# Eight weight buffers and eight gather buffers instead of four in the expert tiles of a six-layer kernel

## The edit

The number of gather buffers (NX) and of weight buffers (NC) becomes eight; store buffers (NY) stay at four. The four extra weight buffers lie in `held1`. To make room, the small tiles `xT2`, `sg2`, `h2` and `hT2` move into `e[1]` and `f[1]`, with their sizes and their count of two unchanged. The extra weight buffers signal on semaphores of the first layer's loads, so the waits carry an offset. Waits of later layers on reused semaphores get the matching totals.

```diff
@@ -37,7 +37,9 @@
 NT = TOP0 * T // P + E0 - 1
 CW = C * 2 * I0 + D
 XC = D + E0
-NX = 4
+NX = 8
+NY = 4
+NC = 8
 ROUND = 12582912.0
 KR = 100
 KM = 102
...
@@ -220,11 +222,14 @@
             nonlocal at_
             out = [held[:, at_ + u * width:at_ + (u + 1) * width] for u in range(n)]
             at_ += n * width
...
             return out
 
-        xg, yst = hold(NX, XC), hold(NX, D)
-        xT2, sg2, h2, hT2 = hold(2, D), hold(2, I0), hold(2, I0), hold(2, P)
+        xg, yst = hold(NX, XC), hold(NY, D)
+        xT2, sg2, h2 = ([e[1][:, at_ + u * w:at_ + (u + 1) * w] for u in range(2)]
+                        for at_, w in ((0, D), (2 * D, I0), (2 * D + 2 * I0, I0)))
+        hT2 = [f[1][:, u * P:(u + 1) * P] for u in range(2)]
+        cw = [w[:, 0:CW] for w in wraw] + [held1[:, u * CW:(u + 1) * CW] for u in range(NC - NW)]
         picked, wcol = hold(2, E0), hold(1, NX)[0]
         top_slot, tile_f, lane_f, tile_x = hold(4, E0)
         endc = hold(1, 1)[0]
...
@@ -242,7 +247,9 @@
                  "in_tile": 9, "hot": 10, "experts": 11, "expert_columns": 12}
         TABLES = TABLE["expert_columns"] + B + 1
         SUMS = {"counts": 1, "slots": 2, "ends": 3, "experts": 4}
-        USED = [16 * len(range(k, NT, NX)) for k in range(NX)]
+        GATHERED = [16 * len(range(k, NT, NX)) for k in range(NX)]
+        STORED = [16 * len(range(k, NT, NY)) for k in range(NY)]
+        WEIGHED = [16 * len(range(k, NT, NC)) for k in range(NC)]
         token_rows = nc.dram_tensor("token_rows", [T, XC], F32).ap()
         slot_rows = nc.dram_tensor("slot_rows", [NT * P, D], F32).ap()
 
...
@@ -281,6 +288,16 @@
         def loaded(eng, layer):
 
             eng.wait_ge(S(f"{layer}_loaded"), 16 * len(loads[layer]))
+
+        def weights_sem(i):
+
+            k = i % NC
+            return S(f"m_w{k}") if k < NW else S(f"A{k - NW}_loaded")
+
+        def weights_before(i):
+
+            k = i % NC
+            return 0 if k < NW else 16 * len(loads[f"A{k - NW}"])
 
         def settle(eng):
 
...
@@ -394,23 +411,23 @@
             def tile_weights(i):
 
                 expert = sp.value_load(eidx[0:1, i:i + 1], min_val=0, max_val=E0 - 1)
-                if i >= NW:
-                    sp.wait_ge(S("S_down"), i - NW + 1)
+                if i >= NC:
+                    sp.wait_ge(S("S_down"), i - NC + 1)
                     settle(sp)
-                sp.dma_start(wraw[i % NW][:, 0:CW], a["C_w"][bass.ds(expert, 1)].rearrange("o p n -> p (o n)"))\
-                  .then_inc(S(f"m_w{i % NW}"), 16)
+                sp.dma_start(cw[i % NC], a["C_w"][bass.ds(expert, 1)].rearrange("o p n -> p (o n)"))\
+                  .then_inc(weights_sem(i), 16)
 
             def tile_rows(i):
 
                 sp.wait_ge(S("S_y"), i + 1)
                 settle(sp)
-                sp.dma_start(slot_rows[i * P:(i + 1) * P, :], yst[i % NX]).then_inc(S(f"m_t{i % NX}"), 16)
-
-            for i in range(NW):
+                sp.dma_start(slot_rows[i * P:(i + 1) * P, :], yst[i % NY]).then_inc(S(f"m_t{i % NY}"), 16)
+
+            for i in range(NC):
                 tile_weights(i)
             for i in range(NT):
-                if i + NW < NT:
-                    tile_weights(i + NW)
+                if i + NC < NT:
+                    tile_weights(i + NC)
                 tile_rows(i)
                 if i == 8:
                     for M in ("D", "E"):
...
@@ -1187,13 +1204,13 @@
 
             def gate_up(i):
 
-                pe.wait_ge(S(f"m_w{i % NW}"), 16 * (i // NW + 1))
+                pe.wait_ge(weights_sem(i), 16 * (i // NC + 1) + weights_before(i))
                 pe.wait_ge(S("S_xt"), i + 1)
                 if i >= 2:
                     pe.wait_ge(S("S_h"), i - 1)
                 for c in range(C):
                     mm = pe.matmul(ps[:, 2 + i % 2, 0:2 * I0], xT2[i % 2][:, c * P:(c + 1) * P],
-                                   wraw[i % NW][:, c * 2 * I0:(c + 1) * 2 * I0], start=(c == 0), stop=(c == C - 1))
+                                   cw[i % NC][:, c * 2 * I0:(c + 1) * 2 * I0], start=(c == 0), stop=(c == C - 1))
                 mm.then_inc(S("S_gu"), 1)
 
             def h_T(i):
...
@@ -1208,7 +1225,7 @@
                 pe.wait_ge(S("S_ht"), i + 1)
                 if i >= 2:
                     pe.wait_ge(S("S_y"), i - 1)
-                pe.matmul(ps[:, 6 + i % 2, 0:D], hT2[i % 2][0:I0, :], wraw[i % NW][0:I0, C * 2 * I0:CW], start=True,
+                pe.matmul(ps[:, 6 + i % 2, 0:D], hT2[i % 2][0:I0, :], cw[i % NC][0:I0, C * 2 * I0:CW], start=True,
                           stop=True).then_inc(S("S_down"), 1)
 
             x_T(0)
...
@@ -1639,9 +1656,9 @@
             def y_copy(i):
 
                 act.wait_ge(S("S_down"), i + 1)
-                if i >= NX:
-                    act.wait_ge(S(f"m_t{i % NX}"), 16 * (i // NX))
-                act.activation(yst[i % NX], ps[:, 6 + i % 2, 0:D], ACT.Copy).then_inc(S("S_y"), 1)
+                if i >= NY:
+                    act.wait_ge(S(f"m_t{i % NY}"), 16 * (i // NY))
+                act.activation(yst[i % NY], ps[:, 6 + i % 2, 0:D], ACT.Copy).then_inc(S("S_y"), 1)
 
             act_exponentials(act, "B", 1)
             x_copy(0)
...
```

More of the change, by code:

```diff
@@ L222, in hold @@
             at_ += n * width
-            assert at_ <= held.shape[1]
+            assert at_ <= held.shape[1], at_
             return out
-        xg, yst = hold(NX, XC), hold(NX, D)
-        xT2, sg2, h2, hT2 = hold(2, D), hold(2, I0), hold(2, I0), hold(2, P)
+        xg, yst = hold(NX, XC), hold(NY, D)
[3 more added lines that the diff above has]
+        cw = [w[:, 0:CW] for w in wraw] + [held1[:, u * CW:(u + 1) * CW] for u in range(NC - NW)]
         picked, wcol = hold(2, E0), hold(1, NX)[0]
@@ L1914, in expert_sums @@
             t = fin[b % 2]
-            dve.wait_ge(S(f"S_x{b % 2}"), USED[b % 2] + 16 * TOP0 * (b // 2 + 1))
+            dve.wait_ge(S(f"S_x{b % 2}"), GATHERED[b % 2] + 16 * TOP0 * (b // 2 + 1))
             then(dve.tensor_tensor(t[:, 0:4 * D], t[:, 0:4 * D], t[:, 4 * D:8 * D], ALU.add), 1)
@@ L2232, in step @@
                     if t == 0 and not first(j):
-                        dve.wait_ge(S(f"m_t{k}"), (j * 16 + USED[k]))
+                        dve.wait_ge(S(f"m_t{k}"), (j * 16 + STORED[k]))
                 elif t == 0:
-                    dve.wait_ge(S(f"m_t{k}"), (j * 16 + 16 + USED[k]))
+                    dve.wait_ge(S(f"m_t{k}"), (j * 16 + 16 + STORED[k]))
                 dve.tensor_tensor(a2[t], a1[t], wbc[k][:, t * HALF:(t + 1) * HALF], ALU.mult)\
@@ L2389, in pool_split @@
         def pool_split(pool, L, x, u, k, j):
-            pool.wait_ge(S(f"m_w{k}"), (j * 16 + 16 + USED[k]))
+            pool.wait_ge(S(f"m_w{k}"), (j * 16 + 16 + WEIGHED[k]))
             settle(pool)
@@ L2456, in pool_sparse @@
             for k in range(NX):
-                pool.wait_ge(S(f"S_x{k}"), USED[k])
+                pool.wait_ge(S(f"S_x{k}"), GATHERED[k])
             pool_biases(pool)
-            for k in range(NX):
-                pool.wait_ge(S(f"m_t{k}"), USED[k])
+            for k in range(NY):
+                pool.wait_ge(S(f"m_t{k}"), STORED[k])
             settle(pool)
@@ L2463, in pool_sparse @@
                 token_slots(b)
-            pool.wait_ge(S("S_x0"), USED[0] + 16 * TOP0 * 3)
+            pool.wait_ge(S("S_x0"), GATHERED[0] + 16 * TOP0 * 3)
             pool_roots(pool, "C", 0)
@@ L2467, in pool_sparse @@
                 token_slots(b)
-            pool.wait_ge(S("S_x1"), USED[1] + 16 * TOP0 * 4)
+            pool.wait_ge(S("S_x1"), GATHERED[1] + 16 * TOP0 * 4)
             pool_roots(pool, "C", 1)
```

## The program it belongs to

```python
# _L0_ffn_ref: x (T=1024, 256), E=64 experts, I=96, K=8
probs = jax.nn.softmax((x @ gate_weight.T).astype(jnp.float32), axis=-1)
routing_weights, selected_experts = lax.top_k(probs, K)
routing_weights = routing_weights / routing_weights.sum(axis=-1, keepdims=True)
combine = zeros((T, E)).at[arange(T)[:, None], selected_experts].add(routing_weights)
for e in range(E):
    gate, up = jnp.split(x @ gate_up_weights[e], 2, axis=-1)
    final = final + combine[:, e:e + 1] * ((jax.nn.silu(gate) * up) @ down_weights[e])
```

## Baseline

| what | value |
|---|---|
| median of three runs | 1098.8 us (1096.12 to 1101.08) |
| the profiled execution's own time | 1097.69 us |
| span of its trace | 1095.9 us |
| mean granted TensorE clock, share of full | 0.926 |
| PE busy | 829.9 us, 76% |
| DVE / ACT / POOL busy | 544.7 / 435.0 / 324.4 us |
| DMA over the span | 121.05 MB, 110 GB/s |

### One profiled run, no edit

The page is one execution under the profiler, slowest core; times in us unless marked ns, Lnnn a source line. Parts: engine busy times, 40 slices in busy tenths (PEclk is TensorE's granted clock), DMA queues, the critical chain, the costliest instruction groups (busy, mean ns, idle before and its releaser), DMA issues. The chain is left out here.

```text
span 1095.9 us, 19301 instructions
## 1 busy us (share of the span) xinstructions
PE 829.9 (76%) x5734; PEld 633.4 (58%) x5734; DVE 544.7 (50%) x1870; ACT 435.0 (40%) x1033; POOL 324.4 (30%) x505
## 2 busy tenths in 40 slices
PE   6999997662665565766655805689999998999994
PEld 5788884351544454544444402356778786688883
DVE  3776786921222222222223124767888884555555
ACT  4778772031333233333222102123477775432231
POOL 1121222041233333233223476632100103344340
PEclk9999998887899999899888956889999999999997
DMA  6000000169688878788777332201111112375501
GB/s 222 2 2 2 2 21 30 49 175 255 188 226 221 228 214 223 209 230 223 188 182 173 110 105 77 68 6 27 41 31 38 34 25 74 62 166 120 112 20 39
DMA packets 73033, 121.05 MB, mean 110 GB/s; under 512 B 15337, under 2 KB 43797, under 8 KB 72798
## 3 DMA queue, kind: packets, MB, share of 16 engines
q1 hardware_dynamic: 63482, 90.46, 29.8%
q0 software_dynamic: 9456, 29.44, 11.4%
HBM read 95.51 MB, written 19.57 MB: 105 GB/s over the span
## 5 line engine op out<-in xcount | busy, mean ns | idle before, releaser
L1195 PE MATMUL ps<-wraw,held 128*128 128x192 f32 x508 | 127.1, 377 | 153.8 <-DMA wraw<-in_C_w 153.7
L2437 POOL DMA_INDIRECT held<-token_rows,f x127 | 120.3, 948 | 294.0 <-DVE held L1878 172.5
L1195 PEld LDWEIGHTS ps<-wraw,held 128*128 128x128 f32 x508 | 88.7, 209 | 181.7 <-DMA wraw<-in_C_w 181.5
L1895 DVE COPY held<-ps 96x128 f32<-96x128 f32 x127 | 36.5, 288 | 290.0 <-PE ps L1204 290.0
L1637 ACT ACTIVATE held<-ps 128x96 f32<-128x96 f32 x127 | 31.9, 251 | 222.4 <-PE ps L1195 222.4
L1142 PE MATMUL ps<-shared 128*128 128x512 f32 x408 | 100.3, 395 | 0.0
L2297 POOL TENSOR_SCALAR newton<-agg 128x1 f32<-128x1 f32 x32 | 7.1, 223 | 290.5 <-DVE agg L1710 290.4
L1142 PEld LDWEIGHTS ps<-shared 128*128 128x128 f32 x408 | 77.1, 190 | 17.8 <-issue 1.5
L1211 PE MATMUL ps<-wraw,held 96*128 96x256 f32 x254 | 82.9, 410 | 0.0
L2447 POOL DMA_INDIRECT held<-slot_rows,sidx x64 | 62.7, 979 | 33.5 <-issue 18.8
L1644 ACT ACTIVATE held<-ps 128x256 f32<-128x256 f32 x127 | 48.8, 384 | 45.0 <-PE ps L1211 45.0
(11 more groups left out here) (278 smaller groups left out, 1952.2 us busy)
## 6 DMA issues: line engine op xcount, KB each, us to landing
wraw<-in_C_w SPq DMA_DIRECT2D x127, 320.0 KB, 3.7
slot_rows<-held SPq DMA_DIRECT2D x127, 128.0 KB
kbd<-combine_F SPq DMA_DIRECT2D x15, 512.0 KB
wraw<-in_F_w SPq DMA_DIRECT2D x17, 384.0 KB, 6.9
kbd<-kbd SPq DMA_DIRECT2D x96, 32.0 KB, 1.9
held<-token_rows,f POOLq DMA_INDIRECT x127, 4.7
kT<-kbd SPq DMA_DIRECT2D x48, 32.0 KB, 1.8
c_ctx_t<-in_ctx_t SPq DMA_DIRECT2D x1, 1024.0 KB, 8.5
```

Source lines behind the costliest of these rows:

```text
L1195: mm = pe.matmul(ps[:, 2 + i % 2, 0:2 * I0], xT2[i % 2][:, c * P:(c + 1) * P], wraw[i % NW][:, c * 2 * I0:(c + 1) * 2 * I0], start=(c == 0 ...
L2437: pool.indirect_dma_start(xg[i % NX], None, token_rows, bass.IndirectOffsetOnAxis(tidx[:, i:i + 1], 0))\
```

## A guess before measuring

It took the DMA engines' own work as bound: 303 us, less 5 us for early loads, 298 us; at 90 to 95% busy a stage of 314 to 331 us, saving 58 us: 1041 us, range 1017 to 1080.

## Measured

Change in run time: -10.8%.

The kernel with eight weight and eight gather buffers takes 977.53 us (median; 973.55 to 981.26), beside 1097.46 us before. The ratio is 0.8918, with a 95% interval of 0.8851 to 0.8985. The profiled execution took 973.55 us, and its span is 971.7 us. The forecast was 1041 us; the measured saving of 120 us is twice the 58 us that it named. Ratios and their intervals leave out executions in a slower state of the chip (two of nine in the run with the gather buffers alone), while medians count every execution, so a ratio can differ a little from the quotient of the two medians.

A forecast was written before the change was run, and what follows sets the result against it.

The forecast's parts named there:

- the time from issue to landing: Expert tiles: loads issued under two steps ahead take 3.7 us to land; PE idles 153.7 us before the gate-up product.
- gather buffers add little: Expert tiles: token rows are not what PE waits for, so extra gather buffers bring little; no size given.
- The step that failed: Expert tiles: DMA engines' own work as bound, about 0.79 of 384 us, 303 us; stage 314 to 331 us.
- a correction: Before the expert tiles: four more weight loads land early, taking some 5 us of engine work out, 303 to 298 us.
- packets that hold each other up: Expert tiles: part of the DMA busy share may be this; reason given for taking 58 us of 53 to 70.
- The bound it ruled out: Expert tiles: PE needs some 230 us in all, 1.8 us a step, so it does not take over.
- The way to the other side: Expert tiles: stores behind loads hold up ScalarE and PE; 3 us a tile, about 1101 us; slower by over 0.5%: 0.03.

## Afterwards

### Why the prediction was wrong in its size

**The cause.** Before, a tile's weight load was issued less than two steps ahead of its use, and took 3.7 us to land, where PE needs 1.42 us for a step when nothing holds it up. PE therefore stood 153.7 us for weight loads in the 384 us of the expert tiles. The extra weight buffers issue the load four steps earlier; the stage fell to 264 us and the kernel from 1097.46 to 977.53 us. With the weight buffers alone at eight, and gather buffers back at four, the kernel took 978.84 us, which is the whole saving within the noise; with the gather buffers alone it took 1086.08 us beside 1087.6 us before; with six weight buffers 983.11 us. So the cause is the lead of the weight loads, and a lead of two steps more is nearly enough: in that kernel a load took 5.4 to 5.5 us to land, and four steps of 1.42 us are 5.7 us.

**What the prediction had right.** It said that PE waits for the time from issue to landing of a weight load, and not for full DMA engines. The run with 192 instead of 320 KB a load and four buffers, in which the down weights were left out, shows it: 21% fewer bytes a tile took 39 us off, a tenth of the stage, and a landing still took 3.2 us. It also said that gather buffers add little (half a per cent, when they alone were eight), and what follows the stage did stay as it was (487.9 and 487.7 us).

From these two sizes, 128 KB more cost 0.5 us (262 GB/s), so that by estimate some 2.4 us of a landing do not depend on its size. The Trainium skill, page "DMA: Bandwidth & Descriptors", section "Anatomy of one DMA — SWDGE (gpsimd) path", gives a DMA about 2.0 us that do not depend on size, plus its bytes at 436 GB/s, fitted on the GpSimd path. The 2.4 us estimated here for loads from SyncE's queue are near its fixed part, while the 262 GB/s beside other traffic are well below its 436.

**The step that failed.** The prediction then made the DMA's busy share a floor: 0.79 of 384 us, some 298 us after a correction, at 90 to 95% busy a stage of 314 to 331 us. The stage took 264 us with the same bytes. The share was no measure of work that must be done. In the middle of the stage the kernel before moved 217 GB/s at a share of 0.80, the changed one 358 GB/s at 1.02: 65% more for 27% more share. Packets of loads and stores took 3.5 us of the 16 engines per megabyte before and 2.8 us after. The prediction named packets that hold each other up as a reason to stay low, at 58 of 53 to 70 us; with more loads queued the packets took less engine time, not more. The 254 to 296 GB/s that it read at a full share, in the stretch where the weights of later layers are loaded, were not the most either; a stretch of the first loads, at 12 to 20 us of the trace before, runs at a share of 1.02 with 390 GB/s. On a core alone on its memory the Trainium skill, page "HBM Reference", section "Specifications (TRN2)", has about 425 GB/s, well above a core's share of about 358. The 365 GB/s measured with six store buffers and the 390 GB/s are above that share too.

**The bound it ruled out.** It said that PE with 230 us of work does not take over. In the middle of the stage PE now comes closest to being the bound. It is busy 43.6 of 50 us there, and with a fifth fewer bytes and six store buffers at once a tile there still took 1.72 us and the whole kernel 961.56 us. PE's busy time in the stage also shrank, from 230.2 to 205.0 us, for the same matmuls. Part of that is the clock: a gate-up matmul took 326 ns at the median in both kernels and up to 689 and 660 ns, but 377 ns on average before, and 343 and 361 ns after. Fewer of them ran at the lower of the two clock levels (1.2 and 2.4 GHz); the granted clock of 300 to 400 us went from 0.98 and 0.97 to 1.00. It rose as PE waited less; that the shorter waits are the cause was not tested by itself. The prediction's sum had no such term, and it is 25 of the 120 us.

**The way to the other side.** The prediction feared that stores, queued behind up to eight loads with four store buffers, would hold up ScalarE and PE. They do. ScalarE waits 139.4 us for them, nearly as long as PE had waited for loads before, and passes part of it on: after its copy into the store buffer it copies the next tile's transposed rows, and 55.9 of the 58.8 us that PE stands before gate-up products end right behind such a pair. What failed of this path is its size: the stage did not stay at 3 us a tile but fell to 2.1 us. Nor is it a limit by itself: six store buffers remove that wait and give 971.99 us, the same ratio within its interval, because PE then waits 51.9 us for weight loads instead.

**What stays open.** PE is idle 59 us of the stage still. One piece is a stand of 12.55 us from 250 us on, behind a store, while the weights of two later layers pass the same queue. Another is the last 80 us of the stage, at 244 GB/s and a share of 0.97; why the DMA is slower there was not tried. Nor do the runs show why fewer bytes, with the share down to 0.94, leave waits for weight loads in the middle.

### What to carry to other kernels

When PE waits for loads and the DMA share is below 1, compare the lead of a load (steps from its issue to its use, at the pace that the engine has without waits) with its landing time, and add buffers until the lead covers it; behind that point more buffers bring little (six buffers gave 983.11 us, eight 977.53 us). Count with the landing time under the load to come: it was 3.7 us before, and 5.4 to 5.7 us with six and eight buffers. As the floor of what remains take the engine's own pace, here 127 tiles at 1.42 us or some 180 us, and not the DMA's busy share times the length of the stage: the stage of 264 us passed below the 298 us of the share. A wait that the page of a profile puts down to "issue" can still be another engine's wait passed on; read the order of time before it. And before you add buffers against a new long wait, ask what would hold the tile without it.

### What the runs showed of the hardware that was not expected

The busy share of the DMA engines says little of the bytes they move: in the same stage the kernel before moved 217 GB/s at 0.80, the one after 358 at 1.02 and later 244 at 0.99, and with the down weights left out four weight buffers moved 207 at 0.72. With more loads queued a megabyte took less engine time: 3.5 us for loads and stores with four weight buffers, 2.8 us with six or eight.

Towards the end of the stage gathers become dear. Here are the gather queue's rows in the kernel after, from 400 to 460 us:

```profile
q1 hardware_dynamic: 6929, 11.01, 54.7%
q0 software_dynamic: 1098, 3.72, 44.2%
```

The gathers (q0) took 0.442 x 60 / 3.72 = 7.1 us of the engines per megabyte there, against 29.9 / 9.01 = 3.3 us from 300 to 400 us. The change did not bring this: in the kernel before they took 5.8 us per megabyte from 500 to 560 us and 4.2 us from 300 to 400 us. That the late tiles read other rows, or rows that many lanes share, is a guess that no run here tested.
